# Cross attention 0's scores on four 32-row tiles, weights loaded a stage ahead, and 23 expert tiles in a two-layer decoder

### What does this kernel compute?

```python
x = x + L0_attn(layernorm(x))            # causal, 16 heads of 16
x = x + L0_xattn(layernorm(x), ctx)      # cross attention 0, below
x = x + L0_ffn(layernorm(x))             # attention 1, then 8 experts (top 1) and a dense layer
x = x + L1_attn(layernorm(x))            # causal with ALiBi
x = x + L1_xattn(layernorm(x), ctx, side)# gated cross attention, 16 heads of 64
x = x + L1_ffn(layernorm(x))             # SwiGLU

def _L0_xattn_ref(Q, K, V, Wq, bq, Wk, bk, Wv, bv, We, be):
    q = (Q @ Wq + bq).reshape(B, L, 16, 16)
    k = (K @ Wk + bk).reshape(B, S, 16, 16)
    v = (V @ Wv + bv).reshape(B, S, 16, 16)
    A = softmax(einsum('blhe,bshe->bhls', q, k) / sqrt(16))
    return einsum('bhls,bshd->blhd', A, v).reshape(B, L, 256) @ We + be
```

### What was edited?

It has three parts.

1. Cross attention 0: the scores of two query tiles are one unit that takes four PSUM banks. A product has 32 rows of the contraction, two heads, and 128 columns, and each of the four row groups writes to a bank of its own. The mask separates two heads instead of eight. The order of the steps in the plan changes with it, and the exponential has a step of its own.
2. Weights (and the first rows of the dense layer, and the first contexts) are loaded during the stage ahead, into two tiles that live through the kernel, `lane0` and `lane1`. The dense layer's first normalization is also done in the stage ahead. Its 40 warming matmuls become 4.
3. The expert loop covers 23 tiles, which is 4096 / 256 + 8 - 1, with the last one after the loop.

```diff
-                Kd = [sb(st, f"{tag}Kd{i}", [P, NC, J * SC]) for i in range(2)]
+                Kd = [sb(st, f"{tag}Kd{i}", [P, NC, 2 * SC]) for i in range(2)]
...
                         if b < B:
-                            step("scores", b, t, unit_no=n % 2)
+                            if t % 2 == 0:
+                                if n >= 3:
+                                    side("turn", (n - 3) // 4, (n - 3) % 4)
+                                step("scores", b, t)
+                                step("exp", b, t)
+                                step("exp", b, t + 1)
...
-                        if b == B - 1:
+                        if b == B - 2:
                             step(("next_stats", "next_apply")[t % 2], t // 2)
...
-                                take(u, C["shift_done"], n)
-                                for c in range(NC):
-                                    last = nc.tensor.matmul(unit(u)[:, c * J * SC:(c + 1) * J * SC],
-                                                            qT[b % 2][:, c, t * P:(t + 1) * P], Kd[b % 2][:, c, :],
-                                                            start=True, stop=True)
+                                take("scores", C["shift_done"], 2 * n)
+                                for i in range(2):
+                                    for c in range(NC):
+                                        for g in range(G):
+                                            rows, at = slice(32 * g, 32 * g + 32), (2 * i + c) * 2 * SC
+                                            last = nc.tensor.matmul(ps[:, g, at:at + 2 * SC],
+                                                                    qT[b % 2][rows, c, (t + i) * P:(t + i + 1) * P],
+                                                                    Kd[b % 2][rows, c, :], start=True, stop=True)
...
-                                sc = unit(u).rearrange("p (h n) -> p h n", n=SC)
-                                link(nc.vector.reduce_max(top[:, t, :], sc, AX.X))
-                                nc.vector.tensor_tensor(
-                                    Pq[:, t, :, :], sc, top[:, t, :].rearrange("p (h o) -> p h o", o=1).broadcast_to([P, H, SC]),
-                                    ALU.subtract).then_inc(C["shift_done"], 1)
-                                if n > 1:
-                                    sums(n - 1)
...
+                                for i in range(2):
+                                    sc = ps[:, 0:G, i * 4 * SC:(i + 1) * 4 * SC].rearrange("p g (k n) -> p g k n", n=SC)
...
+                                for i in range(2):
+                                    sums(2 * n - 1 + i)
...
+        def load_next(sp, loads, sem):
+            for dst, src in loads:
+                sp.dma_start(dst, src).then_inc(sem, 16)
...
+                            if kind == "scores" and arg == (4, 2):
+                                load_next(sp, next_loads, C["next_in"])
...
-                        keep_warm(0, 40)
+                        keep_warm(0, 4)
...
-                    with eng.Fori(0, MT_N // 2 - 1) as j:
+                    with eng.Fori(0, MT_USED // 2) as j:
                         turn(j, steps)
-                    turn(MT_N // 2 - 1, [steps[0], steps[1][:2] + steps[1][3:]])
+                    turn(MT_USED // 2, [steps[0][:2] + steps[0][3:], []])
```

More of the change, by code:

```diff
@@ L49 @@
 MT_N = 24
-assert MT_N >= B * S // MT_ROWS + E - 1
+MT_USED = B * S // MT_ROWS + E - 1
+assert MT_USED <= MT_N and MT_USED % 2 == 1
 MAXS = 1024.0
@@ L263, in weights_are_in @@
         def weights_are_in(W, sp, n):
-            sp.wait_ge(s["weights_loaded"], W.take(s["weights_loaded"], n))
+            if n:
+                sp.wait_ge(s["weights_loaded"], W.take(s["weights_loaded"], n))
             for e in ("w_pe", "w_act", "w_dve"):
@@ L306, in bass_decoder, with tiles_of, tile @@
         nc.all_engine_barrier()
-        def attention(tag, wqk_d, wv_d, wo_d, causal, alibi=False, qk_bias_d=None, v_bias_d=None, o_bias_d=None,
-                      ln_scale_d=None, ln_bias_d=None, norm_twice=False, rest_of_x=False, add_experts=False, first_kept=None, ahead=False):
+        lanes = [sb(ctx, "lane0", [P, 3336]), sb(ctx, "lane1", [P, 2392])]
+        def tiles_of(lane):
+            at = {"n": 0}
+            def tile(*shape):
+                n = math.prod(shape)
+                at["n"] += n
+                assert at["n"] <= lane.shape[1]
+                flat = lane[:, at["n"] - n:at["n"]]
+                return flat if len(shape) == 1 else flat.rearrange("p (a b) -> p a b", b=shape[1])
+            return tile
@@ new lines, in attention_weights @@
+        def attention_weights(wqk_d, wv_d, wo_d, qk_bias_d=None, v_bias_d=None, o_bias_d=None, ln_scale_d=None,
+                              ln_bias_d=None):
+            tile = tiles_of(lanes[1])
+            w = {"wqk": tile(DC, 2 * D), "wv": tile(DC, D), "wo": tile(2, D), "qk_bias": tile(4), "v_bias": tile(4, HD),
+                 "o_bias": tile(D), "ln_s": tile(DC), "ln_b": tile(DC)}
+            loads = [(w["wqk"][:], wqk_d.rearrange("(k p) n -> p k n", p=P))]
+            if qk_bias_d is not None:
+                loads.append((w["qk_bias"][:], qk_bias_d))
+                for j in range(4):
+                    loads.append((w["v_bias"][32 * j:32 * j + 32, :, :],
+                                  v_bias_d.rearrange("(g j c) -> j g c", g=4, j=4)[j:j + 1].broadcast_to([32, 4, HD])))
+            if o_bias_d is not None:
+                loads.append((w["o_bias"][:], broadcast_rows(o_bias_d, D)))
+            if ln_scale_d is not None:
+                loads.append((w["ln_s"][:], ln_scale_d))
+                loads.append((w["ln_b"][:], ln_bias_d))
+            loads.append((w["wv"][:], wv_d.rearrange("(k p) n -> p k n", p=P)))
+            loads.append((w["wo"][:], wo_d))
+            return w, loads
@@ L314, in attention @@
+        def load_next(sp, loads, sem):
+            for dst, src in loads:
+                sp.dma_start(dst, src).then_inc(sem, 16)
+        def attention(tag, w, own_loads, causal, alibi=False, biased=False, affine=False, norm_twice=False, rest_of_x=False,
+                      add_experts=False, first_kept=None, ahead=False, next_loads=(), next_rows=None):
             st = ExitStack()
             with st:
-                wqk = sb(st, tag + "wqk", [P, DC, 2 * D])
-                wv = sb(st, tag + "wv", [P, DC, D])
@@ L450, in plan @@
                         extra = norms(b + 2) if b + 2 < B else []
-                        if ahead and b + 2 == B:
+                        if ahead and b + 2 == B or next_rows is not None and b + 1 == B:
                             extra = [("next_stats",), ("next_rstd",), ("next_apply",)]
@@ L512, in _ @@
                             clear(sp, C)
[L513 to L524, removed]
+                        n = 0
+                        for dst, src in own_loads[:-1]:
+                            n += load(sp, dst, src)
                         sp.wait_ge(s["const_ready"], W.take(s["const_ready"]))
@@ L538, in _ @@
                             fixed_rows(0)
-                        sp.dma_start(wo[:], wo_d).then_inc(A["wo_in"], 16)
+                        for dst, src in own_loads[-1:]:
+                            sp.dma_start(dst, src).then_inc(A["wo_in"], 16)
                         for kind, arg, n, bank in steps:
@@ L821, in _ @@
                                 if i == 0:
-                                    if b == 0:
+                                    if b == 0 and own_loads:
                                         pe.wait_ge(A["wo_in"], 16)
@@ L1005, in attention, with cross_weights, cross_attention @@
             nc.all_engine_barrier()
-        def cross_attention(tag, wq_d, wk_d, wv_d, wo_d, kmask_d, bias, first_kept):
+        def cross_weights(wq_d, wk_d, wv_d, wo_d, kmask_d, bias):
             NC = D // P
-            J = P // HD
+            tile = tiles_of(lanes[0])
+            w = {"wq": tile(DC, D), "wk": tile(DC, D), "wv": tile(DC, D), "wo": tile(NC, D), "kmask": tile(2 * SC),
+                 "bq": tile(NC), "bk": tile(NC), "bv": tile(D), "bo": tile(D), "ctx": tile(D)}
+            loads = [(w[n][:], d.rearrange("(k p) n -> p k n", p=P))
+                     for n, d in (("wq", wq_d), ("wk", wk_d), ("wv", wv_d), ("wo", wo_d))]
+            loads += [(w["kmask"][:], kmask_d), (w["bq"][:], bias[0]), (w["bk"][:], bias[1]),
+                      (w["bv"][:], broadcast_rows(bias[2], D)), (w["bo"][:], broadcast_rows(bias[3], D))]
+            loads += [(w["ctx"][half * SC:(half + 1) * SC, :], a["ctx"][0]) for half in range(2)]
+            return w, loads
+        def cross_attention(tag, w, first_kept, next_loads):
+            NC = D // P
+            G = P // 32
             HC = H // 2
@@ L1016, in cross_attention @@
             with st:
[L1017 to L1026, removed]
+                wq, wk, wv, wo, kmask = w["wq"], w["wk"], w["wv"], w["wo"], w["kmask"]
```

(65 more changed lines are left out.)

192 lines of the change are left out of this document (86 added, 106 removed).

### What does the profiler show before the change?

One profiled execution on the slowest core, in us unless ns is written; L12 is line 12 of the kernel. 1 busy time (PEld: TensorE's weight loads), 2 busy tenths in 40 slices (PEclk: granted clock), 3 DMA queues, 4 the chain that ended last, 5 costly groups with the idle time before them and its releaser, 6 DMA issues. The chain is left out here.

```text
span 3040.8 us, 39486 instructions
## 1 busy us (share of the span) xinstructions
PE 2791.8 (92%) x15410; PEld 1637.0 (54%) x15410; DVE 1567.6 (52%) x2597; ACT 1101.4 (36%) x1448; POOL 619.3 (20%) x787
## 2 busy tenths in 40 slices
PE   6999997986899998799989999899999899999999
PEld 3445443553233322366668888545555467776555
DVE  4667775884788888433111111267776444453322
ACT  2444444541555655312112222134444343331110
POOL 1334334431123221100400000212110122220000
PEclk8899999998999999899999999989999899999999
DMA  6325222101011111210135555435233100000000
GB/s 89 48 36 71 30 29 71 47 1 44 29 52 52 38 36 36 87 56 14 55 120 181 182 183 182 84 42 64 43 51 43 60 2 23 11 1 7 14 14 21
DMA packets 152814, 171.04 MB, mean 56 GB/s; under 512 B 25916, under 2 KB 139324, under 8 KB 152636
## 3 DMA queue, kind: packets, MB, share of 16 engines
q1 hardware_dynamic: 147672, 154.28, 22.1%
q0 software_dynamic: 4992, 14.69, 1.5%
HBM read 88.42 MB, written 25.17 MB: 37 GB/s over the span
## 5 line engine op out<-in xcount | busy, mean ns | idle before, releaser
L963 DVE TENSOR_REDUCE a1Mx<-ps 128x2 f32<-128x1024 f32 x256 | 306.4, 1211 | 49.1 <-PE ps L756 44.6
L843 ACT ACTIVATE a1Pt<-ps 128x1024 f32<-128x1024 f32 x256 | 256.6, 1022 | 162.8 <-PE ps L734 162.6
L963 DVE TENSOR_REDUCE a0Mx<-ps 128x4 f32<-128x512 f32 (+2 forms) x192 | 197.3, 1039 | 84.6 <-PE ps L716 83.3
L963 DVE TENSOR_REDUCE a2Mx<-ps 128x4 f32<-128x512 f32 (+2 forms) x192 | 197.2, 1040 | 72.3 <-PE ps L716 72.2
L843 ACT ACTIVATE a0Pt<-ps 128x1024 f32<-128x1024 f32 (+1 forms) x192 | 164.0, 879 | 109.7 <-PE ps L739 108.2
L843 ACT ACTIVATE a2Pt<-ps 128x1024 f32<-128x1024 f32 (+1 forms) x192 | 164.1, 880 | 105.4 <-PE ps L716 105.4
L2358 ACT ACTIVATE e_hT<-ps,e_b 128x256 f32<-128x256 f32 x192 | 80.5, 470 | 300.7 <-PE ps L2322 300.7
L2331 PE MATMUL ps<-e_w,e_hT 128*128 128x256 f32 x768 | 172.2, 382 | 12.2 <-ACT e_hT L2358 12.2
L716 PE MATMUL ps<-mask_q,identb 128*128 128x128 bf16 (+2 forms) x704 | 176.8, 251 | 0.0
L2322 PE MATMUL ps<-e_xsT,e_w 128*128 128x256 f32 x768 | 171.4, 382 | 2.4 <-DMA e_w<-L_ffn_W 2.4
L2331 PEld LDWEIGHTS ps<-e_w,e_hT 128*128 128x128 f32 x768 | 143.9, 190 | 36.7 <-ACT e_hT L2358 18.1
(11 more groups left out here) (325 smaller groups left out, 5091.2 us busy)
## 6 DMA issues: line engine op xcount, KB each, us to landing
e_w<-L_ffn_W SPq DMA_DIRECT2D x48, 1024.0 KB, 7.4
a0Q<-a0parts SPq DMA_DIRECT2D x64, 128.0 KB, 4.2
a0K<-a0parts SPq DMA_DIRECT2D x64, 128.0 KB, 5.8
a1Q<-a1parts SPq DMA_DIRECT2D x128, 64.0 KB, 2.6
a1K<-a1parts SPq DMA_DIRECT2D x128, 64.0 KB, 2.6
a2Q<-a2parts SPq DMA_DIRECT2D x64, 128.0 KB, 4.2
a2K<-a2parts SPq DMA_DIRECT2D x64, 128.0 KB, 5.5
sorted_rows<-x0zeros SPq DMA_DIRECT2D x8, 768.0 KB, 4.0
```

Of the source, the lines that this page charges most:

```text
L843: nc.scalar.activation(to[:, hs[0]:hs[-1] + 1, 0:w], unit_view(bank, len(hs), w), ACT.Exp, scale=1.0 / math.sqrt(HD)).then_inc(A["exp_done ...
L963: nc.vector.reduce_max(cols, unit_view(bank, len(hs), w), AX.X).then_inc(A["max_done"], 1)
```

### How long did it take before?

| | us |
|---|---|
| time, median of 3 | 3041.82 (3031.96 to 3045.12) |
| the profiled execution's own time | 3042.4 |
| its span | 3040.8 |
| TensorE busy over the span | 2791.8 (92%) |
| VectorE busy | 1567.6 (52%) |
| ScalarE busy | 1101.4 (36%) |
| GpSimd busy | 619.3 (20%) |
| cross attention 0, from 477 to 705 us: TensorE / VectorE busy | 192.64 / 163.40 of 228 |
| experts, from 1558 to 1931 us: TensorE / VectorE busy | 353.50 / 41.05 of 373 |
| dense layer: start of its 40 warming matmuls / of its first row's transposes | 1259.71 / 1270.03 |
| attention 2: start of its 90 warming matmuls (21.29 us) / of its first row's transposes | 1933.05 / 1954.17 |

### Faster or slower?

Slower: a run takes 0.78% more time than it did.

The changed kernel takes 3062.45 us (median of 6, 3061.09 to 3065.47), the one before 3038.78 (median of 6). The ratio is 1.0078, with a 95% interval of 1.0056 to 1.0100: it is slower, by 24 us, where 69 us less were forecast.

What follows compares the result with a forecast made beforehand. The prediction took TensorE to set the pace in cross attention 0 and the experts. It summed 20 + 15 + 25 + 9 = 69 us off 3041.8, near 2973 us, 8 times in 10 between 2940 and 3005.

Steps and rivals of the forecast that it cites:

- 20 us gained in this stage by matmuls: Cross attention 0: 24 us of TensorE time go with cheaper scores, counted as 20 because scores have one buffer, not two.
- 15 by the expert tile: Experts: 23 tiles run in place of 24, one takes 15.0 us and TensorE paces them, so minus 15 us.
- 25 at the starts of three stages: Cross attention 0, attention 1, gated cross attention: weights loaded a stage ahead remove waits, 25 us after clock losses.
- 9 in the dense layer: Dense layer: first row starts some 9 us sooner without its normalization, 40 warming matmuls and wait for scale vectors.
- Scores on four row groups would cost 37 us instead of 61: Cross attention 0: four 32-row tiles load weights together, 2.3 us a unit, 37 us in 16 units against 61.0.
- The way to a slower time that was priced: Cross attention 0: 32-row weight loads follow one another, 62 us more, kernel near 3055; slower given chance 0.03.
- three quarters of each old product as masked: Cross attention 0: three quarters of each full-array score product of 512 columns was said to be masked to zero.
- The pairing was named as a danger: Cross attention 0: the single score buffer may make VectorE and TensorE wait for each other, eating 20 us, giving 2993.
- The other 49 us: Gains outside the scores: 15 us from experts, 25 from weights a stage ahead, 9 from the dense layer.
- Attention 2, forecast at nothing: Attention 2: it still warms for 21 us and gathers expert rows, so it gains nothing.

### Why was the prediction wrong?

The main cause of the slower time is the order of work in cross attention 0, not its matmuls: with two query tiles in a unit, evictions (copies out of PSUM) that TensorE waits for stand in the queues of VectorE and ScalarE behind the unit's own work. The stage took 279.0 us, 228.6 before, and spreading that work between the evictions, with the same matmuls, took it to 225.3. The prediction said 2973 us, with 20 us gained in this stage by matmuls, 15 by the expert tile, 25 at the starts of three stages and 9 in the dense layer. Measured: 3062.45 us.

- **Scores on four row groups would cost 37 us instead of 61.** The mechanism was right and its size underrated: 20.3 us. 32 instructions of 128 columns take 1.17 us, with their 32 weight loads beside them; the reading that two 64-row tiles load their weights together carried over to four 32-row tiles. The Trainium skill, "TensorEngine Tiling (Array Packing)", section "Key Properties", says that different tiles can execute weight loads and matmuls in parallel; the trace agrees. The way to a slower time that was priced, loads one behind the other and a kernel near 3055, did not happen, though the time came out close to that number. The prediction also reads three quarters of each old product as masked; it is seven eighths, as each of the eight heads keeps 16 of 128 rows, and three quarters is what the new products leave out. No term hangs on it.
- **The matmuls saved would shorten the stage by 20 us: this is the step that failed.** Behind it stood that TensorE sets the pace, at 193 of 228 us, and that VectorE's work does not grow. Both were true of the kernel before. But the change also issues the work of two query tiles at once. VectorE has one block of eight instructions, 7.6 us long, and ScalarE has two exponentials one behind the other that wait for it; the evictions of keys, transposed rows, mixed values and of the output stand behind them in the program of their engine; and TensorE needs the PSUM units that those evictions free. This wait is what the prediction left out. TensorE's idle time in the stage rose from 36.0 to 91.1 us, and 40.5 us of it were waits for the eviction of the keys, 1.7 before. The stage grew by 50.4 us although its scores begin 12.3 us into it instead of 21.1.
- **The clock took back most of what the matmuls saved.** TensorE's busy time fell by 4.7 us only, where the scores fell by 40.7: after a wait of 5.4 us the granted clock was 0.50, that is 1.2 GHz in place of 2.4, and eight transposes took 1.94 us instead of 1.04; over the stage it fell from 0.96 to 0.81. The query projections took 45.8 us instead of 31.8 and the transposes of the probabilities 45.0 instead of 35.0. The row groups are not the reason: with them and one tile a unit, at a granted clock of 0.93, the two took 31.8 and 36.6 us.
- **The pairing was named as a danger but priced too low.** The prediction let VectorE and TensorE wait for each other at the cost of the 20 us, and saw it in the single score buffer. With row groups, a single buffer and one tile a unit the kernel took 2980.4 us, a ratio of 0.979 to the one before and close to the 2973 forecast, and scores waited 14.3 us for the buffer. With two tiles a unit and full-width products it took 3104.3 us. So the harm is in the two-tile unit with its order of steps: 73.3 us of the stage with row groups (279.0 against 205.7), 97.9 us with full-width products (319.4 against 221.4).
- **The queues' order does most of it.** With two tiles a unit kept, but VectorE's sums moved behind the other evictions, the kernel took 3037.2 us; with the second exponential moved as well, 3006.6 us and a stage of 225.3 us. That is 53.8 of those 73.3 us. For the other 19.6 the cause stays open; TensorE still waited 21.3 us there for the eviction of the keys, which stood behind the unit's two maxima and subtractions. Moving only the keys' product ahead, so that its eviction missed the block, gave 1 us: TensorE then waited for ScalarE's evictions behind the same block.
- **The other 49 us came for the most part.** With the scores put back alone, and the rest of the change kept, the kernel took 3007.9 us, 34 less than the kernel before in the same session (3042.15); the ratio is 0.987, with an interval of 0.981 to 0.993, or 23 to 58 us. By stretches of the changed kernel's profile: the start of cross attention 0 gained 8.8 us, attention 1 10.2 and gated cross attention 7.4, 26.4 where 25 were forecast; the dense layer with the experts gained 20.9 where 24 were. Attention 2, forecast at nothing, took 476.3 to 480.9 us in seven kernels with the change's other parts and 478.6 before.
- **Within them, the dense layer's 9 us were too many.** An expert tile still takes 15.0 us, so it leaves 5.9 for the dense layer's start and the rest of the two stages. The first row's transposes do start 9.4 us sooner after the warming matmuls that end attention 1 (5.5 us from their start instead of 14.9), but the product behind them only 4.1 us sooner (18.4 instead of 22.5). The first row's normalization is done ahead, yet VectorE evicts that row only behind the second row's normalization, which waits for a load. TensorE waited 11.8 us, 6.5 before, as the changed kernel's timeline shows:

```profile
1309.61 1.04 PE L2020 MATMUL ps<-ident,lane 128*128 128x128 f32 x8
...
1314.83 1.40 DVE L185 BATCH_NORM_STATS2 stats<-m_xr 128x6 f32<-128x256 f32 x4 [9.84 <-DMA m_xr<-normed_plus_attn]
...
1319.43 0.80 DVE L2208 TENSOR_SCALAR xnT<-ps,lane 128x512 f32<-128x512 f32 x1
...
1322.45 3.59 PE L2027 MATMUL ps<-lane,xnT 128*128 128x10 f32 x16 [11.80 <-DVE m_XT L2210]
```

It is the same mistake in small: an eviction queued behind work that waits for something else.

### What carries over to other kernels?

When a change makes an engine's matmuls cheaper and also makes its unit of work larger, price the larger unit by the longest block that it puts into each evicting engine's queue, and look which evictions the pacing engine needs from behind that block; busy shares before the change say nothing of it. If a unit must be large, issue its follow-up work in pieces between the evictions of other work. And if one eviction moved out of the way gives nothing, look whether the wait has come back under another engine's name before the theory is given up.

### What did the runs show of the hardware?

- Four row groups of 32 rows: 32 float32 instructions of 128 columns and as many weight loads in 1.17 us, 37 ns an instruction, in a stage where other shapes stand before and behind them with no idle time between.
- A low granted clock can hide most of a saving of matmuls: 40.7 us fewer in the scores left 4.7 us less of busy time. In the runs the stage's granted clock went with TensorE's idle time, not with the products' shape: 0.96 with 29.7 us idle (full width, one tile), 0.93 with 38.3 (row groups, one tile), 0.90 with 55.8 (two tiles, both parts spread), 0.83 with 69.1 (two tiles, sums moved), 0.81 with 91.1 (the changed kernel), 0.82 with 96.6 (full width, two tiles).
- Up to the end of attention 0 five of the kernels are the same program, and its mark lay anywhere from 466.59 to 482.90 us: a difference of 16 us in this stretch of one profile proves nothing by itself. Other stretches repeat better: gated cross attention took 349.2 to 349.4 us in seven kernels.
- Whether a second score buffer would help the row groups was not tried: with one tile a unit, a unit takes half of each of four banks and the other four serve all other work, so two units would have to share banks. The Trainium skill, "PSUM — Partial Sum Buffer", section "PSUM bank collisions raise a hardware error", says that two engines may not access one bank within one 32-partition quadrant at the same time; no run here shows it.
